# Token routing in two parts, one during attention and one between expert steps, with a new memory layout

## What was changed

The 16 groups of 128 tokens are split in two parts: groups 0 to 9 (batches 0 to 4) and groups 10 to 15 (batches 5 to 7). The first part's choice, counts and slots and the first quarter of its table run in attention iteration 8, the rest of the table in iteration 9, the last. It gives 13 tiles, all full, which the first 13 of the 39 expert steps take. The last batch's output projection, second layer norm and gate move into expert steps 1 to 3, and the second part's routing into steps 3 to 12. One attention iteration less is run. Tiles now have a column in a table by expert (8 x 10 columns for the first part, 8 x 16 for the second), and each step reads its column number. The first 18 steps are written out, where it was 6. Sync starts the loads of experts and biases in iterations 8 and 9. Buffers are laid out anew, so that what routing needs doesn't lie on what attention still uses; the experts' matmuls use other PSUM banks. The core of the diff:

```diff
+TA = 10
+FIRST = -((NE * (P - 1) - 2 * TA * P) // P)
+LAST = MAX_TILES + 1 - FIRST
+PARTS = (slice(0, TA), slice(TA, TT))
+LOCAL = (TA, TT)
+COLS = tuple(NE * n for n in LOCAL)
+UNROLLED = 18
...
-            for n in range(-1, NB + ATT_LAG):
+            for n in range(-1, NB + 2):
                 attention(core, name, eng, Step(n // 2, n % 2))
-            attention_over(core, eng)
-            routing(core, eng)
-            pipeline(eng, MAX_TILES, MOE_LAG, lambda it: experts(core, name, eng, it), first=6)
+            if name != "sync":
+                pipeline(eng, MAX_TILES, MOE_LAG, lambda it: experts(core, name, eng, it), first=UNROLLED)
             finish(core, eng)
...
+        if it.v == NB:
+            experts_sync(core, eng)
+        elif it.v == NB + 1:
+            experts_rest_sync(core, eng)
         return
+    choosing, placing = it.v == NB, it.v == NB + 1
...
+    if choosing and name == "gpsimd":
+        routing_gpsimd(core, eng)
+    if choosing and name == "vector":
+        memory_over(core, eng)
+        routing_choice(core, eng, 0)
+    if placing and name == "vector":
+        routing_table(core, eng, 0, 1)
...
+    if placing and name == "tensor":
+        table_product(core, eng, 0, 0)
...
+    if choosing and name == "tensor":
+        prefix_product(core, eng, 0)
+    if placing and name == "tensor":
+        table_product(core, eng, 0, 1)
...
+    if choosing and name == "scalar":
+        routing_exp(core, eng, 0)
+    if choosing and name == "vector":
+        routing_counts(core, eng, 0)
+        first_tiles(core, eng)
+    if placing and name == "tensor":
+        table_product(core, eng, 0, 3)
+        b1_transpose(core, eng)
+    if placing and name == "vector":
+        routing_table(core, eng, 0, 2)
+        routing_table(core, eng, 0, 3)
+        routing_index(core, eng, 0)
...
+    if choosing and name == "vector":
+        routing_slots(core, eng, 0)
+        routing_table(core, eng, 0, 0)
...
+def experts_sync(core, e):
     t, r = core.t, core.r
+    core.e["av"].wait(e, LAST_BATCH.back(1), 3)
+    load_expert(core, e, EARLY, core.E["experts_in"])
+    memory_over(core, e)
...
+def experts_rest_sync(core, e):
+    for x in range(EARLY + 1, NE):
+        if x == EARLY + 2:
+            core.e["p_hT"].wait(e, LAST_BATCH)
         load_expert(core, e, x, core.E["experts_in"])
...
+def table_product(core, e, g, c):
+    r, buf = core.r, c % 2 if g == 0 else 0
+    if g == 1 and c == 0:
+        e.wait_ge(r["counted"], 2)
+    e.wait_ge(r["slots"], 4 * g + c + 1)
+    for tt in range(count(g)):
+        mm = e.matmul(core.psum[(0, 7)[g]][:, 0:3 * COLS[g]], core.row_hot[g][buf][:, tt, :],
+                      core.tile_vals[g][buf][:, tt, :, :, :].rearrange("p a e t -> p (a e t)"),
+                      start=c == 0 and tt == 0, stop=c == 3 and tt == count(g) - 1)
+    mm.then_inc(r["table"], 1)
...
+def routing_table(core, e, g, c):
+
+    r, j, n, width = core.r, c // 2, count(g), LOCAL[g]
+    first = PARTS[g].start + c % 2 * n
+    tiles, buf = slice(first, first + n), c % 2 if g == 0 else 0
+    row_hot, tile_vals = core.row_hot[g][buf], core.tile_vals[g][buf]
+    hot, vals = core.local_hot[g], core.local_vals[g]
+    if c >= 1:
+        e.wait_ge(r["slots"], 4 * g + c)
+    if c >= 2 and g == 0:
+        e.wait_ge(r["table"], c - 1)
+    if c >= 1 and g == 1:
+        e.wait_ge(r["table"], 4 + c)
+    link(core, e.tensor_tensor(hot[:, :, :], bc(core.iota_f[:, 0:width], [P, n, width], 1),
+                               bc(core.slot_tile[:, j, tiles], [P, n, width], 2), ALU.is_equal))
+    e.tensor_tensor(row_hot[:, :, :], bc(core.iota_f[:, :], [P, n, P], 1),
+                    bc(core.slot_row[:, j, tiles], [P, n, P], 2), ALU.is_equal)
+    settle(core, e)
+    for a, val in enumerate((core.token_f[:, j, tiles], core.weight_hi[:, j, tiles].bitcast(F32),
+                             core.weight_lo[:, j, tiles])):
+        link(core, e.tensor_tensor(vals[:, a, :, :], hot[:, :, :], bc(val, [P, n, width], 2), ALU.mult))
+    settle(core, e)
+    for a in range(3):
+        last = e.tensor_tensor(tile_vals[:, :, a, :, :], bc(core.onehot[:, j, tiles, :], [P, n, NE, width], 3),
+                               bc(vals[:, a, :, :], [P, n, NE, width], 2), ALU.mult)
...
+        if n == 0:
             eng.wait_ge(core.r["idx"], 1)
+            for b in (3, 4):
+                core.xn_stored.wait(eng, Step(b // 2, b % 2))
+        if n == FIRST:
+            eng.wait_ge(core.r["idx"], 2)
+            for b in (6, 7):
+                core.xn_stored.wait(eng, Step(b // 2, b % 2))
         at(0, ex_gather)
+        if n == 1:
+            st_moments(core, name, eng, LAST_BATCH, it, 2)
         at(4, ex_scatter)
-        return
-    at(1, ex_weights)
-    at(1, ex_rows_t)
-    at(2, ex_hidden)
-    at(3, ex_out)
+    elif name == "tensor":
+        if n == 1:
+            st_output(core, name, eng, LAST_BATCH, it)
+        at(1, ex_rows_t)
+        at(2, ex_hidden)
+        if n == 2:
+            st_router_transpose(core, name, eng, LAST_BATCH, it)
+        if n == 5:
+            prefix_product(core, eng, 1)
+        if n in (9, 10, 11, 12):
+            table_product(core, eng, 1, n - 9)
+        at(3, ex_out)
+        if n == 3:
+            st_router(core, name, eng, LAST_BATCH, it)
+    elif name == "scalar":
+        at(1, ex_rows_t)
+        at(2, ex_hidden)
+        if n == 2:
+            store_normalised(core, eng, LAST_BATCH)
+            st_router_transpose(core, name, eng, LAST_BATCH, it)
+        if n == 5:
+            routing_exp(core, eng, 1)
+    elif name == "vector":
+        if n != 2:
+            at(1, ex_weights)
+        if n == 1:
+            st_output(core, name, eng, LAST_BATCH, it)
+            st_moments(core, name, eng, LAST_BATCH, it, 2)
+            ex_weights(core, name, eng, Step(0, 1))
+            st_normalise(core, name, eng, LAST_BATCH, it, 2)
+        at(2, ex_hidden)
+        if n == 12:
+            routing_index(core, eng, 1)
+        at(3, ex_out)
+        if n == 3:
+            st_router(core, name, eng, LAST_BATCH, it)
+            routing_choice(core, eng, 1)
+        elif n == 5:
+            routing_counts(core, eng, 1)
+        elif n == 6:
+            last_tiles(core, eng)
+        elif n == 7:
+            routing_slots(core, eng, 1)
+        elif n in (8, 9, 10, 11):
+            routing_table(core, eng, 1, n - 8)
```

More of the change, by code:

```diff
@@ L220, in plan_attention @@
-def plan_attention(core):
-    sb = partial(buffer, core)
[L222 to L255, removed]
@@ new lines, in plan_memory, with place @@
+def plan_memory(core):
+    top = core.top // 32 * 32
+    places = top - NE * PLACE * 4
+    def place(x):
+        return places + x * PLACE * 4
+    plan_shared(core)
+    zone = core.cursor
+    plan_late(core)
+    late_end = core.cursor
+    plan_early(core)
+    assert core.cursor <= places
+    core.cursor = place(NE - 3)
+    plan_even_stacks(core)
+    assert core.cursor <= place(NE - EARLY)
+    core.cursor = places
+    plan_odd_stacks(core)
+    assert core.cursor <= place(NE - 3)
+    core.cursor = zone
+    plan_late_experts(core, late_end)
+    assert core.cursor <= places
+    core.cursor = places
+    core.experts_w = buffer(core, "experts_w", [NE * PLACE])
+    core.cursor = places
+    core.choice_rows = [buffer(core, f"choice_rows{i}", [2, CHUNK, D]) for i in range(CHUNKS)]
@@ new lines, in plan_early @@
+def plan_early(core):
+    sb = partial(buffer, core)
+    core.neg_half = sb("neg_half", [P])
+    for i in range(2):
+        core.tr_hi[i], core.tr_lo[i] = sb(f"tr_hi{i}", [KT, S], F32R), sb(f"tr_lo{i}", [KT, S], F32R)
+    for n in ("q", "p"):
+        core.hi[n], core.lo[n] = sb(n + "_hi", [KT, S], F32R), sb(n + "_lo", [KT, S], F32R)
+    core.hi["v"], core.lo["v"] = sb("v_hi", [KT, VCOLS], F32R), sb("v_lo", [KT, VCOLS], F32R)
+    for m, n in SPLIT_WEIGHTS + [("attn", "Wvo")]:
+        if (m, n) != ("xattn", "Wo"):
+            core.w[m, n] = (sb(f"{m}{n}h", [KT, D], F32R), sb(f"{m}{n}l", [KT, D], F32R))
+    core.bias_row = {k: sb("bias_" + "_".join(k), [D])
+                     for k in (("attn", "bo"), ("xattn", "bv"), ("xattn", "bo"))}
@@ L267, in plan_attention, with plan_late_experts @@
+    core.full = sb("full", [KT, S])
     core.mask_int = core.full[:, :, :].bitcast(I32)
-def plan_experts(core):
+    core.q_sq, core.k_sq = sb("q_sq", [KT, S]), sb("k_sq", [KT, S])
+    core.prob = sb("prob", [KT, S])
+def plan_late_experts(core, late_end):
     sb = partial(buffer, core)
+    core.hid_t = [sb(f"hid_t{i}", [FT, P]) for i in range(2)]
+    core.y = [sb(f"y{i}", [D]) for i in range(2)]
+    start = core.cursor
+    row_hot, tile_vals = sb("row_hot", [count(1), P], F32R), sb("tile_vals", [count(1), 3, *col_shape(1)], F32R)
+    end, core.cursor = core.cursor, start + KT * S * 4
+    assert core.cursor == late_end
@@ L272, in plan_experts @@
     core.b1_rows = sb("b1_rows", [P])
+    core.cursor = end
```

(189 more changed lines are left out.)

373 lines of the change are left out of this document (173 added, 200 removed).

## The program it belongs to

```python
x = x + attn(layernorm(x))                       # exp of negative distances, softmax, projection
x = x + xattn(ctx, ctx, layernorm(x), mask)      # 16 heads of width 16
xs = layernorm(x)                                # (2048, 256)
gate_logits = xs @ Wg                            # (2048, 8)
weights, sel = top_k(gate_logits, 2)
weights = softmax(weights)
h = relu(xs @ W1[e] + b1[e])                     # 256 -> 1024, for each expert e
out_e = h @ W2[e] + b2[e]                        # 1024 -> 256
x = x + sum_k weights[:, k] * out_e[sel[:, k]]
```

## The kernel as it stood

| | us |
|---|---|
| median of 3 runs | 725.16 (723.11 to 729.22) |
| profiled execution | 720.86, its span 719.0 |
| PE (TensorE matmul) busy | 618.7, 86% of the span |
| PEld (weight load) busy | 552.7, 77% |
| DVE (VectorE) busy | 385.5, 54% |
| ACT (ScalarE) busy | 225.9, 31% |
| POOL (GpSimd) busy | 188.0, 26% |
| mean granted TensorE clock | 0.936 of full speed |

### Profiler output for the unedited kernel

How to read it: one execution, slowest core, us unless ns; L and a number is a source line. 1 busy time by engine, 2 the same in 40 slices (tenths; PEclk the granted TensorE clock), 3 DMA queues, 4 the chain that set the end, 5 groups by cost and what they waited for, 6 DMA issues and landing times. The chain is left out here.

```text
span 719.0 us, 13964 instructions
## 1 busy us (share of the span) xinstructions
PE 618.7 (86%) x4510; PEld 552.7 (77%) x4552; DVE 385.5 (54%) x964; ACT 225.9 (31%) x536; POOL 188.0 (26%) x257
## 2 busy tenths in 40 slices
PE   0667899999999999989942499999999999999960
PEld 0656788889898989877642489999999999999950
DVE  1354766767676866565159345444444444444426
ACT  1343345454545454624600022212121212121200
POOL 7120121211111120100010324444444444444310
PEclk9969999999999999999965599999999999999995
DMA  7219627162534435260006876101011101011119
GB/s 200 88 27 194 71 36 86 21 82 39 67 54 57 64 44 77 32 74 16 17 20 219 284 251 205 36 31 36 29 40 35 36 26 44 26 39 28 30 31 321
DMA packets 47593, 55.95 MB, mean 78 GB/s; under 512 B 6398, under 2 KB 43230, under 8 KB 47552
## 3 DMA queue, kind: packets, MB, share of 16 engines
q1 hardware_dynamic: 41264, 45.40, 30.4%
q0 software_dynamic: 3872, 9.35, 4.2%
q10 hardware_dynamic: 2416, 0.67, 0.4%
HBM read 34.12 MB, written 9.31 MB: 60 GB/s over the span
## 5 line engine op out<-in xcount | busy, mean ns | idle before, releaser
L1498 PE MATMUL bank<-slots_t,w_now 128*128 128x128 f32 x1248 | 146.9, 276 | 0.0
L1498 PEld LDWEIGHTS bank<-slots_t,w_now 128*128 128x128 f32 x1248 | 143.8, 193 | 0.1
L1529 PE MATMUL bank<-experts_w,hid_t 128*128 x624 | 141.0, 379 | 0.0
L1529 PEld LDWEIGHTS bank<-experts_w,hid_t 128*128 128x128 f32 x624 | 115.7, 190 | 14.1
L1012 DVE TENSOR_REDUCE row_max<-bank 128x2 f32<-128x512 f32 x128 | 81.4, 684 | 18.6 <-PE bank L1004 18.3
L1455 POOL DMA_INDIRECT choice_rows_dram<-y,scatter_now x39 | 53.5, 1372 | 131.1 <-DVE y L1539 124.9
L1517 ACT ACTIVATE hid_t<-bank,b_tile 128x128 f32<-128x128 f32 x156 | 44.6, 369 | 129.9 <-DVE b_tile L1504 80.8
L1483 DVE COPY w_now<-experts_w 128x2048 f32 x39 | 49.5, 1270 | 52.6 <-PE bank L1498 49.5
L1073 ACT ACTIVATE exp_ring<-bank 128x512 f32<-128x512 f32 x128 | 67.3, 606 | 26.0 <-PE bank L1061 26.0
L1004 PE MATMUL bank<-k_stack,q_stack 96*128 96x256 f32 x256 | 68.3, 381 | 2.5 <-DMA q_stack<-cq_lo 2.4
L1061 PE MATMUL bank<-q_stack,k_stack 98*128 98x256 f32 x256 | 65.8, 377 | 0.0
(11 more groups left out here) (237 smaller groups left out, 918.3 us busy)
## 6 DMA issues: line engine op xcount, KB each, us to landing
experts_w<-L_ffn_W SPq DMA_DIRECT2D x16, 1024.0 KB
k_stack<-ck_hi SPq DMA_DIRECT2D x32, 128.0 KB, 4.6
q_stack<-cq_hi SPq DMA_DIRECT2D x32, 128.0 KB, 6.5
choice_rows<-choice_rows_dram SPq DMA_DIRECT2D x16, 256.0 KB, 5.7
ctx_in<-ctx SPq DMA_DIRECT2D x8, 256.0 KB, 8.2
k_stack<-ck_lo SPq DMA_DIRECT2D x16, 128.0 KB, 4.9
q_stack<-cq_lo SPq DMA_DIRECT2D x16, 128.0 KB, 8.0
xn_rows<-xn_ffn SPq DMA_DIRECT2D x8, 256.0 KB, 7.4
```

The costliest lines, as they stand in the source:

```text
L1498: mm = eng.matmul(banks[half][:, f * P:(f + 1) * P], core.w1_now[b.p][:, start:start + P], core.slots_t[b.p][:, c, :], start=c == 0, stop= ...
L1529: mm = eng.matmul(ps[:, 0:D], core.hid_t[b.p][:, f, :], core.experts_w[:, bass.ds(x * PLACE + (KT * FF + f * D), D)], start=f == 0, stop=f ...
```

## A guess before measuring

The prediction took TensorE to bound the kernel on both sides of the change, with VectorE's routing chain between. From 725.2 us it took 30 us for the shortened gap and added 6 and 2 us given back: 703 us, range 690 to 715.

## Measured

Run time went down by 3.4%.

| | before | after |
|---|---|---|
| median, us | 724.46 (4 runs, 723.11 to 729.22) | 700.14 (4 runs, 696.63 to 704.18) |
| profiled execution; its span, us | 720.86; 719.0 | 704.18; 702.5 |
| PE busy, us | 618.7 | 621.2 |
| DVE busy, us | 385.5 | 403.0 |
| mean granted clock | 0.936 | 0.952 |

The ratio is 0.9655, 95% interval 0.9577 to 0.9733: 24.3 us faster by the medians, 16.5 us between the two profiled spans. The two differ because the profiled execution of before (720.86 us) is faster than the four timed ones, and that of after is the slowest of its four. Those four fall in two pairs, 696.6 and 697.5 us at a mean granted clock of 0.962 and 0.965, 702.8 and 704.2 us at 0.953 and 0.952.

What follows compares the result with a forecast made beforehand.

Steps and rivals of the forecast that it cites:

- the one on the gathers: Before the regular steps: two gathers of about 6 us each, first tile turned between, start them near 386 instead of 415.69 us.
- TensorE bounds both sides and the gap between is VectorE's chain: Attention and expert steps keep TensorE full; between them, from 360 to 400 us, VectorE works 28.9 us and TensorE 16.2 us.
- Hiding costs attention 4 us of held-up scores and 5 us of table products, 9 us together: In attention: counts delay the next scores by 4 us; twenty table products at 0.2 us each, with waits, add 5 us.
- Attention's exponentials end near 368 us and the index, the token number of each slot, is ready near 371 us: At attention's end, with routing hidden: exponentials end near 368 us, the index near 371 us.
- About 8 us are given back between the expert steps, 6 of TensorE's own work and 2 of waits: Expert steps: last gate, prefix product and twelve table products cost about 6 us; VectorE's chains in steps 5 to 7, 2 us.
- The strongest way to a slower kernel, VectorE's routing doesn't hide, 731 us: Routing delays attention about 31 us, expert steps about 20, against some 45 removed: 731 us; slower by over 1%, chance 0.04.
- The 39 tiles and the end stay as they are: Expert steps and the kernel's end: the 39 tiles and the end were forecast to stay unchanged.

## Review

### Why the prediction was right, and where its terms were off

The forecast was 703 us (690 to 715), and 700.1 us was measured, with the mechanism that it named. One step missed, the one on the gathers, and several terms were mis-sized; that the total came so close is in part luck, as the errors offset one another. The main cause of the gain is the first part's routing, a serial chain on VectorE that used to stand between attention and the first expert step and now runs under attention's exponentials. With that part alone put back behind attention, and the new memory layout, the early loads and the moved tail kept, the kernel took 725.6 us: 25.5 us more than the changed kernel, and as much as before (724.5 us).

- *TensorE bounds both sides and the gap between is VectorE's chain.* Right. From the transposes of the last batch's heads to the second tile's W1 product it was 54.4 us before and is 16.4 us now, 38 us less.
- *Hiding costs attention 4 us of held-up scores and 5 us of table products, 9 us together.* Right in kind, too high in size: iteration 8 grew by 1.8 us and iteration 9 by 3.6 us, 5.4 us together. Two other profiles with the first part hidden, in which the clock from 72 to 108 us was 1.00 as before, have the last batch's heads turned at 366.6 and 366.7 us, 5.3 to 5.4 us later than the kernel before. From 320 to 330 us VectorE was 7.83 of 10 us busy while TensorE was full. The row maxima held up in iteration 8 cost at most those 1.8 us, and five table products took 0.72 to 0.83 us, not 1 us. The working behind the 0.2 us for one product was loose: eight in 1.98 us at half the clock, for tables twice as wide, give 0.25 us.
- *Attention's exponentials end near 368 us and the index, the token number of each slot, is ready near 371 us.* The last exponential ended at 364.1 us and GpSimd took the first column of the index at 368.0 us, in a profile that was 3.3 us late ahead of the moved work. So both came some 6 to 7 us earlier than forecast, set against the kernel before.
- *Two gathers of about 6 us each, with the turning of the first tile between them, bring the regular steps to 386 us.* The sum came out (the second tile's W1 started at 386.36 us), by another route, and this is the step that missed. The first two gathers overlap one another and the last batch's projection. The third, for which TensorE waits, was held until 378.29 us, since GpSimd has the reciprocal deviation of the last batch's layer norm ahead of it and stands 5.19 us waiting for VectorE's moments; then it took 7.34 us among the expert loads. What was saved on the index was lost here. With the deviation moved behind that gather the stretch became 6.4 us shorter and the kernel took 695.8 us; with experts 3 to 7 held until it had landed, it took 3.55 us, the stretch became 5.3 us shorter and the kernel took 697.4 us. The intervals of these two meet that of the changed kernel, so their sizes rest on one profile each.
- *About 8 us are given back between the expert steps, 6 of TensorE's own work and 2 of waits.* The work came out and the waits were twice as long. From the third to the twelfth tile 9.0 us went, of which TensorE stood still for 4.1 us (420 to 470 us), waiting for the copy of W1 (1.2 us) and for tables; the other 4.9 us are the added products. The steps' chains of small operations kept VectorE up to 7.85 of 10 us busy. Another 2.4 us went between the second and the third tile, by the last batch's gate (about 0.8 us) and a W1 product partly at half the clock (5.09 instead of 3.57 us); the forecast had the gate and not the clock. So 5.7 us are work, 4.1 us waits and 1.5 us clock. With the second part's routing left out, the kernel took 691.0 us, 9.2 us less than the changed one, and the nine steps took 65.2 us, their unhindered time, instead of 74.2.
- *The strongest way to a slower kernel, VectorE's routing doesn't hide, 731 us.* It didn't happen in attention: 5.4 us instead of 31. Between the expert steps it happened in part, 4.1 us of waits.
- *The 39 tiles and the end stay as they are.* The steps from the twelfth on do, at 7.25 us each. The end, from the last two W2 products on, took 33.3 us instead of 31.8 us in the profiles, and 32.4 to 33.1 us in those of the six kernels that the experiments made of the changed one; why stays open.
- Other causes carry little. The last batch's tail put back ahead of the steps cost 2.3 us by the traces (703.4 us), as gathers ran beside it that TensorE would otherwise have waited for. Experts 3 to 7 loaded later made nothing slower (698.5 us). The missing attention iteration, the layout, the PSUM banks and the early loads of experts 1 and 2 weren't tried one by one; all of them together, without the hiding, left the kernel at 725.6 us.

The four times of this kernel spread by 7.5 us. Part of it is the granted clock in attention: in the six profiles with the first part hidden the last batch's heads were turned at 366.6 and 366.7 us where the clock was 1.00 from 72 to 108 us, and between 368.7 and 371.6 us where it was 0.91. Why it differs between executions stays open.

### What to carry to other kernels

A serial chain of small operations between two full stages is worth moving under the stage ahead, if the engine that runs it has room there: look at its busy share beside the bound engine's in exactly that stretch, not over the span. Once the chain is gone, ask what the next stage waits for first, and look at the order of instructions on the engine that issues its transfers: with one small operation of the stage before moved from ahead of a gather to behind it the stretch became 6.4 us shorter, and with bulk loads kept away from that gather 5.3 us, each by one profile. The part that can't be hidden ahead is cheap only while each step keeps spare time on the engine that gets it; here the 4.0 us of small operations for the tile numbers in a step of 7.25 us made TensorE wait 1.2 us, and the 2.6 us for a table 0.4 to 1.1 us.

The Trainium skill, Perfetto Trace Analysis, section "Optimization Strategy", says that a kernel with several regimes may gain by interleaving them besides tuning each. This case agrees: neither regime became faster in itself, attention growing by 5.4 us and the steps up to the twelfth tile by 9.0 us, and 24.3 us were gained.

### What the runs showed of the hardware

- A gather of 128 rows took 2.7 us when the queues were quiet, 3.55 us with only the rest of the traffic of that moment, and 4.9 to 7.3 us beside loads of expert weights of 1 MB each.
- VectorE's operations on 128x8 elements took 0.16 to 0.17 us and the copy of 128x2048 took 1.23 us, so 256 times the elements cost only seven times the time; the length of a chain of such small operations goes mostly by their number. The Trainium skill, VectorE: DVE Perf Modes, section "The TRN2 errata — SBUF-src ops pay a fixed extra latency per instruction", tells of a fixed extra cost per instruction for operations that read SBUF. These rows agree that small operations are mostly fixed cost; how much of it is extra they don't show.
- TensorE's granted clock after the change was 1.00 (2.4 GHz) from 376 to 380 us, with TensorE busy all but 0.03 of these 4 us, and 0.50 (1.2 GHz) from 384 to 389 us, at the end of a wait of 5.18 us and behind it (it ended at 385.67 us); the W1 product there took 5.09 us. In the profile of the kernel with the deviation moved, TensorE waited at most 0.75 us for a gather, the clock was 1.00 from 376 to 392 us, and the same product took 3.57 us. Ahead of the first tile it had fallen there too, to 0.54 from 368 to 370 us, around a wait of 1.50 us for VectorE.
